# Expert gate and up biases from per-tile columns on ScalarE and VectorE, and the last chunk's output accumulated in the expert banks

**Trace summary.** One profiled execution on the slowest core, in us unless ns is written; L12 is line 12 of the kernel. 1 busy time (PEld: TensorE's weight loads), 2 busy tenths in 40 slices (PEclk: granted clock), 3 DMA queues, 4 the chain that ended last, 5 costly groups with the idle time before them and its releaser, 6 DMA issues.

```text
span 1859.0 us, 30204 instructions
## 1 busy us (share of the span) xinstructions
PE 1601.1 (86%) x9676; PEld 1233.0 (66%) x9676; DVE 1322.5 (71%) x1894; ACT 1177.5 (63%) x2114; POOL 913.4 (49%) x789
## 2 busy tenths in 40 slices
PE   5847765886689998999989999899998999889985
PEld 2315543753476777877778777888778787687864
DVE  5866856787768866678666786767776577766793
ACT  1427745675567767577665777657776586765770
POOL 2135778777872553345533455434454345633440
PEclk8878978897789998999989999999999999999997
DMA  6248333443334766778666777778767777766872
GB/s 206 79 151 292 113 116 107 128 133 115 107 108 117 170 157 152 154 166 182 148 149 151 174 171 160 159 152 180 166 146 178 149 153 170 168 139 148 184 144 53
DMA packets 249592, 278.74 MB, mean 150 GB/s; under 512 B 99115, under 2 KB 201996, under 8 KB 248460
## 3 DMA queue, kind: packets, MB, share of 16 engines
q1 hardware_dynamic: 189260, 187.89, 37.2%
q0 software_dynamic: 60176, 88.94, 24.0%
HBM read 178.19 MB, written 107.05 MB: 153 GB/s over the span
## 4 chain that ended last, share of the span: by engine, by line
PE 53%; POOL 14%; issue 12%; DVE 9%; DMA 5%; ACT 5%; SPq 1%; POOLq 0%; DVEq 0%; ACTq 0%
PE p_gu L1524 11%; POOL slot_store L512 9%; PE p_u L1497 7%; PE p_h L1485 7%; PE p_xd L1536 5%; DVE h L1177 4%; PE p_side L1381 3%; DMA out_y<-y_rows,token_of 3%; PE p_side L1440 3%; PE p_side L1370 3%; PE p_xd L1506 3%; PE p_gu L1516 2%; DVE y L1187 2%; PE p_side L1346 1%; POOL sp_back L479 1%
## 5 line engine op out<-in xcount | busy, mean ns | idle before, releaser
L540 POOL DMA_INDIRECT out_y<-y_rows,token_of x144 | 226.5, 1573 | 571.0 <-ACT y_rows L806 501.2
L787 ACT ACTIVATE decay_sb<-delta,a_neg 128x512 f32<-128x512 f32 x512 | 365.9, 717 | 116.1 <-DVE h L1177 115.4
L1497 PE MATMUL p_u<-ident,u_area 128*128 128x128 f32 x2048 | 328.8, 287 | 102.9 <-DVE h L1177 75.1
L1177 DVE TENSOR_TENSOR_SCAN h<-decay_sb,h_kept,p_u 128x512 f32<-128x512 f32 x256 | 321.8, 1272 | 130.8 <-PE p_u L1497 95.3
L1177 DVE TENSOR_TENSOR_SCAN h<-decay_sb,p_u 128x512 f32<-128x512 f32 x256 | 306.5, 1212 | 144.4 <-PE p_u L1497 102.8
L1497 PEld LDWEIGHTS p_u<-ident,u_area 128*128 128x128 f32 x2048 | 254.0, 147 | 192.1 <-DVE h L1177 73.9
L778 ACT ACTIVATE u_area<-du,bcT 128x512 f32<-128x512 f32 x512 | 356.1, 712 | 0.3
L1187 DVE SCALAR_TENSOR_TENSOR y<-p_h,bcT,y 128x512 f32<-128x512 f32 x512 | 355.0, 735 | 1.3 <-PE p_h L1485 0.9
L1485 PE MATMUL p_h<-ident,h 128*128 128x128 f32 x2048 | 311.1, 286 | 27.4 <-DVE y L1187 25.9
L1524 PE MATMUL p_gu<-area 128*128 128x128 f32 x2304 | 304.2, 283 | 0.8 <-DMA area<-in_expert_w 0.8
L512 POOL DMA_INDIRECT slot_store<-row_ring,slot_of x256 | 258.2, 1008 | 75.1 <-issue 75.1
(11 more groups left out here) (172 smaller groups left out, 1788.7 us busy)
## 6 DMA issues: line engine op xcount, KB each, us to landing
area<-in_expert_w SPq DMA_DIRECT2D x288, 384.0 KB, 4.2
row_ring<-slot_store SPq DMA_DIRECT2D x144, 256.0 KB, 4.6
x_row<-row_store SPq DMA_DIRECT2D x8, 580.0 KB, 6.5
slot_store<-spare_row SPq DMA_DIRECT2D x1, 4640.0 KB, 17.8
row_ring<-row_store SPq DMA_DIRECT2D x8, 580.0 KB, 4.8
w_col<-slot_store SPq DMA_DIRECT2D x288, 0.5 KB
odd_sum<-spare_row SPq DMA_DIRECT2D x1, 4224.0 KB, 36.0
area<-in_x SPq DMA_DIRECT2D x8, 512.0 KB, 4.9
```

The source lines that it names most:

```text
L540: pool.indirect_dma_start((io["out"], odd_sum)[j][:, :], bass.IndirectOffsetOnAxis(ap=token_of[:, k, j:j + 1].bitcast(U32), axis=0), y_row ...
L787: act.activation(decay_sb[:, g % 2, :], delta[c % 2][:, g, :], ACT.Exp, scale=a_neg[:, s * G + g:s * G + g + 1])\
L1177: dve.tensor_tensor_scan(h[n % 2][:, g, :], decay_sb[:, g % 2, :], p_u[g % 2][:, :], initial, ALU.mult, ALU.add).then_inc(S["scan"], 1)
L1497: mm = pe.transpose(p_u[g % 2][:, t * P:(t + 1) * P], u_area[:, slot, g * P:(g + 1) * P], ident[:, :])
```

**Starting point.**

| | before |
|---|---|
| median of 3 runs | 1857.15 us (1853.41 to 1860.2) |
| the profiled execution | 1860.82 us, its span 1859.0 us |
| PE busy (matmuls) | 1601.1 us, 86% |
| DVE busy | 1322.5 us, 71% |
| ACT busy | 1177.5 us, 63% |
| POOL busy | 913.4 us, 49% |

**Computes.**

```python
x = x + mamba(xn) + moe(xn)          # xn = layernorm(x)
# mamba: in_proj, conv of 4 taps, silu, delta = softplus(...), then for 512 channels and 16 states
h = exp(delta * A) * h + delta * B * x_in
y = sum_over_states(h * C) + D * x_in
mamba = (y * silu(z)) @ out_proj_w.T
# moe: 32 experts, 8 for each token, width 128
gate = silu(xn @ Wg[e] + bg[e])
up = xn @ Wu[e] + bu[e]
routed = sum_over_chosen(weight * ((gate * up) @ Wd[e] + bd[e]))
moe = routed + shared_expert(xn)
```

**Patch.** The two matmuls that put the biases of a pair into p_gu are taken out. Before the steps, two matmuls make one bias column for each of the 288 tiles, and ScalarE keeps three tables of them: gate, half the gate, and up. The tanh now takes its bias from a column and is issued per tile; VectorE adds 1 to the tanh in an operation of its own, and each of the two products is issued per tile, with the bias column added in it.

The last chunk's output no longer goes through p_side. It is accumulated in the two p_gu banks: the parts that don't need y come first, y is turned in the p_u banks, and the output matmuls of one group stand behind the turning of the next one.

Besides, SHARE changes in three places, some small tiles now lie in z_gate, and within the steps several pieces of work stand earlier or later in the queues.

```diff
-SHARE = (8, 7, 8, 8, 8, 8, 8, 8, 8, 8, 7, 8, 8, 8, 8, 8)
+SHARE = (8, 7, 6, 8, 8, 8, 8, 8, 8, 8, 8, 5, 8, 8, 8, 8)
...
+            def keep_bias():
+                act.wait_ge(S["bias_made"], 2)
+                act.activation(gate_bias[:, :], p_gu[0][:, 0:TILES], ACT.Copy).then_inc(S["bias_kept"], 1)
+                act.activation(half_gate_bias[:, :], p_gu[0][:, 0:TILES], ACT.Copy, scale=0.5).then_inc(S["bias_kept"], 1)
+                act.activation(up_bias[:, :], p_gu[1][:, 0:TILES], ACT.Copy).then_inc(S["bias_kept"], 1)
+
             def gate(q):
                 act.wait_ge(S["gu"], q + 1)
-                wait(act, S["gated"], q - 1)
-                act.activation(gate_tanh[q % 2], p_gu[q % 2][:, 0:2 * NI], ACT.Tanh, scale=0.5).then_inc(S["gate_tanh"], 1)
+                wait(act, S["gated"], 2 * (q - 1))
+                for j in range(2):
+                    act.activation(gate_tanh[q % 2][:, j * P:(j + 1) * P], p_gu[q % 2][:, j * P:(j + 1) * P], ACT.Tanh,
+                                   scale=0.5, bias=half_gate_bias[:, 2 * q + j:2 * q + j + 1]).then_inc(S["gate_tanh"], 1)
...
             def gated_up(q):
-                dve.wait_ge(S["gate_tanh"], q + 1)
-                dve.scalar_tensor_tensor(out=gated[q % 2], in0=gate_tanh[q % 2], scalar=1.0, in1=p_gu[q % 2][:, 0:2 * NI],
-                                         op0=ALU.add, op1=ALU.mult).then_inc(S["gated"], 1)
-                dve.wait_ge(S["gated"], q + 1)
+                dve.wait_ge(S["gate_tanh"], 2 * (q + 1))
+                dve.tensor_scalar(gate_tanh[q % 2], gate_tanh[q % 2], 1.0, None, ALU.add).then_inc(S["gate_sig"], 1)
+                dve.wait_ge(S["gate_sig"], q + 1)
+                for j in range(2):
+                    mine, tile = slice(j * P, (j + 1) * P), 2 * q + j
+                    dve.scalar_tensor_tensor(out=gated[q % 2][:, mine], in0=p_gu[q % 2][:, mine],
+                                             scalar=gate_bias[:, tile:tile + 1], in1=gate_tanh[q % 2][:, mine],
+                                             op0=ALU.add, op1=ALU.mult).then_inc(S["gated"], 1)
+                dve.wait_ge(S["gated"], 2 * (q + 1))
                 wait(dve, S["down"], q - 1)
-                dve.tensor_tensor(hid[q % 2], gated[q % 2], p_gu[q % 2][:, 2 * NI:4 * NI], ALU.mult).then_inc(S["hid"], 1)
+                for j in range(2):
+                    mine, tile = slice(j * P, (j + 1) * P), 2 * q + j
+                    dve.scalar_tensor_tensor(out=hid[q % 2][:, mine],
+                                             in0=p_gu[q % 2][:, 2 * NI + j * P:2 * NI + (j + 1) * P],
+                                             scalar=up_bias[:, tile:tile + 1], in1=gated[q % 2][:, mine],
+                                             op0=ALU.add, op1=ALU.mult).then_inc(S["hid"], 1)
...
             def gate_up(q, j):
                 if j == 0:
                     pe.wait_ge(S["xgT"], q + 1)
-                    wait(pe, S["hid"], q - 1)
-                    both = expert_of[:, 2 * q:2 * q + 2].rearrange("e (t o) -> e t o", o=1).broadcast_to([2 * NE, 2, P])
-                    for i in range(2):
-                        pe.matmul(p_gu[q % 2][:, i * 2 * NI:(i + 1) * 2 * NI], expert_b[:, i * NI:(i + 1) * NI], both,
-                                  start=(i == 0), stop=False, skip_group_check=True)
+                    wait(pe, S["hid"], 2 * (q - 1))
+                    if q < 2:
+                        pe.wait_ge(S["bias_kept"], 3)
...
+            def bias_columns():
+                pe.wait_ge(S["tile_expert"], 1)
+                for i in (0, 1):
+                    pe.matmul(p_gu[i][:, 0:TILES], expert_b[:, i * NI:(i + 1) * NI], expert_of[:, :], start=True,
+                              stop=True).then_inc(S["bias_made"], 1)
...
+            begin_last_out()
             for t in range(TT):
                 turn_h(ALL_STEPS - 1, t)
-            for s, place_no in sorted(table):
-                beside(table, CHUNKS, s, place_no)
+            for g in range(G):
+                if g == 0:
+                    pe.wait_ge(S["y"], TT * ALL_STEPS)
+                wait(pe, S["last_z"], g - 1)
+                turn_last_y(g)
+                if g >= 1:
+                    last_out(g - 1)
+            last_out(G - 1)
...
+            def add_last_out(half):
+                pool.wait_ge(S["last_out"], half + 1)
+                pool.wait_ge(S["added0"], 16 * adds_before_out[CHUNKS - 1, half])
...
@@ the steps on TensorE: where gate_up(first, 0), turn_u(n, 3) and others stand
                 if down_pair(n - 1, 1) is not None:
                     down(down_pair(n - 1, 1))
+                if first is not None:
+                    gate_up(first, 0)
                 turn_u(n, 2)
                 if first is not None:
-                    gate_up(first, 0)
                     gate_up(first, 1)
...
+                turn_u(n, 3)
                 beside(table, c, s, 2)
-                turn_u(n, 3)
...
@@ the steps on VectorE: add_y(n - 1, 2) and add_y(n - 1, 3) stand apart, before the last scan
                 scan(n, 2)
+                if n >= 1:
+                    add_y(n - 1, 2)
                 if gu_pair(n, 0) is not None:
                     gated_up(gu_pair(n, 0))
                 beside(table, c, s, 2)
+                if n >= 1:
+                    add_y(n - 1, 3)
                 scan(n, 3)
-                if n >= 1:
-                    add_y(n - 1, 2)
-                    add_y(n - 1, 3)
```

More of the change, by code:

```diff
@@ L103, in build_program @@
         tile_expert = sb("tile_expert", [1, TILES], I32)
+        up_bias = sb("up_bias", [P, TILES])
+        gate_bias = sb("gate_bias", [P, TILES])
+        half_gate_bias = sb("half_gate_bias", [P, TILES])
         minus_half = sb("minus_half", [P, TT])
@@ L120, in build_program @@
         rstd = sb("rstd", [P, 2, TT])
-        logits = sb("logits", [P, TT, NE])
         top = sb("top", [P, TT, TOPK])
[L123 to L126, removed]
         aff_sum = sb("aff_sum", [P, TT])
@@ L138, in build_program @@
         z_gate = sb("z_gate", [P, G, T])
+        logits, without_top, aff_e, aff = [z_gate[:, 0, i * P:(i + 1) * P].rearrange("p (t e) -> p t e", e=NE)
+                                           for i in range(4)]
+        aff_top = z_gate[:, 1, 0:P].rearrange("p (t e) -> p t e", e=NE)
         scratch = sb("scratch", [P, G, T])
@@ L223, in build_program @@
             counted tot scan_mask upto before r_count r_int r_tiles r_tf r_cum r_before r_first r_next r_end r_valid
-            place0 place1 place masked slots slot_of spare spare_d spare_m bounds bound_t bound_cols past_upto
+            place0 place1 place masked slots slot_of spare spare_d spare_m bounds bound_t bound_cols past_upto bias_made bias_kept
             expert_of eid tile_expert
-            filled got xnT past_in past_out x_taken conv0 conv conv_tanh xs_sig xs2 z_tanh z_gate sh_tanh sh_sig
-            sp_abs  sp_e sp_back sp_rest sp_added sp_ln delta du du_t yz o_tok
+            filled got past_in past_out conv0 conv conv_tanh xs_sig xs2 z_tanh sh_tanh sh_sig
+            sp_abs  sp_e sp_back sp_rest sp_added sp_ln delta du
             uT u decay scan hT y h_kept
-            x_turned xgT gu gate_tanh gated hid down y_rows""".split()
+            last_yT last_z last_filled last_out x_turned xgT gu gate_tanh gate_sig gated hid down y_rows""".split()
         S = {n: sem("s_" + n) for n in names}
@@ L272, in kinds_of @@
             kinds = set()
-            if c >= 1:
+            if 1 <= c < CHUNKS:
                 kinds.add("post")
@@ L405, in load_pair @@
                   .then_inc(S_no[k], 16)
-            keep_rows(0)
             load_x(4)
             load_x(5)
+            keep_rows(0)
             load_x_row(0)
@@ L547, in add_pair @@
                 add_tile(2 * q + 1)
+            def add_last_out(half):
+                pool.wait_ge(S["last_out"], half + 1)
+                pool.wait_ge(S["added0"], 16 * adds_before_out[CHUNKS - 1, half])
+                first = (CHUNKS - 1) * T + 2 * half * P
+                target = io["out"][first:first + 2 * P, :].rearrange("(t p) d -> p t d", p=P)
+                pool.dma_start(target, o_tok[half], accum_op=ALU.add).then_inc(S["added0"], 16)
             def add_odd_sum():
@@ L565, in _ @@
             make_rstd(4)
+            make_rstd(5)
             number_rows(2)
             number_rows(3)
-            make_rstd(5)
             make_rstd(6)
@@ L586, in _ @@
                     keep_h(n - 1)
+                beside(table, c, s, 1)
+                spread_some(n)
                 if down_pair(n - 1, 1) is not None:
                     add_pair(down_pair(n - 1, 1))
-                beside(table, c, s, 1)
                 if down_pair(n, 0) is not None:
                     add_pair(down_pair(n, 0))
-                spread_some(n)
                 beside(table, c, s, 2)
             add_odd_sum()
-            add_out(0)(CHUNKS - 1)
```

(87 more changed lines are left out.)

**Effect.** The edit saved 3.2% of the run time.

| | before | after |
|---|---|---|
| median | 1858.68 us (1853.41 to 1861.64, 4 runs) | 1799.33 us (1791.71 to 1800.63, 4 runs) |
| ratio to before | | 0.9675, 95% interval 0.9639 to 0.9711 |
| profiled execution | 1860.82 us, span 1859.0 | 1798.54 us, span 1796.7 |

What follows compares the result with a forecast made beforehand. The prediction took TensorE to bound the expert steps, busy over 95%. Gains of 46 us there and 5 at the end, less 1 for the bias columns, made 50 us: 1857 to 1807 us, range 1780 to 1845.

Steps and rivals of the forecast that it cites:

- The 70 us of matmuls lie in the queue that sets the pace: Expert steps, TensorE: two bias matmuls removed per pair, 0.49 us a pair, 70 us over 144 pairs, all in the pacing queue.
- Two thirds of them, 46 us, remain after the work added on VectorE and ScalarE: Expert steps: TensorE waits for VectorE's scans, so part of the 70 us returns as waits; 46 us counted as gain.
- The added work is 65 us on VectorE and 23 on ScalarE: Pairs' work: split tanh adds 0.16 us a pair on ScalarE; four half products and an addition add 0.45 on VectorE.
- The moved pieces and the new SHARE count nothing: Pieces moved within the queues and the new SHARE: counted as no gain and no loss.
- The end gives 5 us: Last output: first add leaves some 6 us earlier, the second must wait for it to land; 5 us gain counted.
- The bias columns cost 1 us before the steps: Before the steps: making the bias columns costs about 1 us.
- The way to a slower time, about 1870 us, VectorE's longer work going onto the loop of the scans: Expert steps: VectorE's 65 us lengthen the scan loop in full, removed matmuls only filled waits; chance of slower 0.09.

**Why the prediction came out right, and where its steps were wrong.**

The forecast was 1807 us (1780 to 1845) and the measured time 1799.33 us, 59.4 us less than before where 50 were forecast. The main cause is the one that was named: TensorE sets the pace of the expert steps and is spared two matmuls in each of 144 pairs. With these matmuls left out and nothing in their place the kernel went from 1854.93 to 1805.19 us. The removal together with the work that replaces it, the bias part, is worth some 32 of the 59.4 us, the other changes together 26. That the total came out near is in part luck, for two errors cancel: the bias part was counted at 46 us, and of the other changes the moved pieces and SHARE, counted as nothing, are worth some 20 us.

- *The 70 us of matmuls lie in the queue that sets the pace.* Right in kind: in the expert steps TensorE was busy for over 95% of the time. Leaving them out took 49.7 us off, 71% of their busy time.
- *Two thirds of them, 46 us, remain after the work added on VectorE and ScalarE.* Too high: this term was mis-sized. The two thirds are about what the bare removal gives, and the added work costs once more. With the added work alone, the bias matmuls kept and constants in place of the bias columns, the kernel took 1876.37 against 1854.93 us, 21 us longer. Both together give 28 us, with the price of the columns themselves left open; the bias part measured 32 us, by the intervals 23 to 41, beside the other changes (ratio 0.9675 with it, 0.9844 without).
- *The added work is 65 us on VectorE and 23 on ScalarE.* Too low. A product of 128 columns was estimated at 0.26 us and took 0.347, the addition at 0.25 and took 0.409 in the mean, a tanh at 0.27 and took 0.362. Operations that follow each other overlap a little, so busy time tells more: the operations of a pair keep VectorE busy for 1.63 us against 0.83 before, 0.80 us more or 115 us in 144 pairs, and ScalarE for 0.62 against 0.38 us, 35 us in all. The halves alone were well estimated: with a constant in place of the column a product took 0.286 us, and a tanh without one 0.273. The column operand was left out of the count.
- *The moved pieces and the new SHARE count nothing.* This was the wrong step. With everything but the bias part the kernel took 1828.83 us, 26 us less than before, and the end accounts for only 6 to 9 us of it. In its trace 13.2 us come in the expert steps and 9.1 before step 38; of the latter some is chance, since that point moved by 5.6 us with no edit ahead of it. The other changes also seem to decide what the bias part is worth. Put into the old kernel it took only 16 us off (1838.62 against 1854.93), 19 by the ratio. Of what it gains more in the new kernel, about half is idle time of TensorE and half is that the same matmuls ran at a higher granted clock, 0.98 in the expert steps against 0.97. TensorE's waits for scans don't explain it, for the bias part raised them alike, from 17.3 to 42.3 us in the old kernel and from 8.4 to 32.8 us in the new.
- *The end gives 5 us.* From the last product to the second add it went from 17.5 to 8.6 us, so the mechanism holds and is larger. Some of it is the clock: before, the first 12 matmuls behind that product ran at a granted clock of 0.50, the lower level of 1.2 GHz, and took 5.7 us, where the last 12 took 3.1 us at the upper. From step 123 to the end the gain is 6.5 us (75.1 to 68.6).
- *The bias columns cost 1 us before the steps.* No trace can show 1 us here. With the bias part alone step 38 began at 581.7 us, as before, but it moved by 5.6 us in a run with no edit ahead of it.
- *The way to a slower time, about 1870 us, VectorE's longer work going onto the loop of the scans.* It exists but is smaller: 21 us for the added work alone, not the whole of VectorE's extra time, and the removal is worth more than twice that. The 1870 us don't follow from their own terms either: 1857 with 65 us more, nothing from the matmuls and 4 us from the end and the start is 1918.

One part of the change costs time. VectorE's third and fourth additions to y were moved ahead of the pair's products and of the last scan; before them VectorE waited 39.4 us for TensorE between 590 and 1700 us, 0.2 before the change. With VectorE's order put back the kernel took 1787.47 us, ratio 0.9614 (0.9592 to 0.9636) against 0.9675 (0.9639 to 0.9711). These intervals all but touch, but two more kernels with VectorE's old order, and another engine's, were no slower than the kernel after (0.9601 and 0.9638).

Which engine's order brings the gain in the steps stays open. With the order of a step put back on all four engines the ratio was 0.9754 (that kernel also left out 16 matmuls at its end); with VectorE's and ScalarE's put back 0.9601, with VectorE's and TensorE's 0.9638. Either GpSimd's, new in both of these, is what counts, or ScalarE's and TensorE's are each enough. GpSimd's wasn't tried alone, nor was SHARE.

**What to carry to other kernels.**

Where one engine is busy for 95% and two others for 70%, price both sides of a shift: what the removal gives by itself, and what the added work costs by itself, from durations of the very form that will run, constants and columns told apart. Work that is shifted onto a second engine changes when that engine comes back to its other jobs, so the order of the queues should be judged with it: the same shift was worth some 19 us in one order and some 32 in another, a difference that the spread of the runs leaves between 2 and 25 us. And moving a piece earlier in a queue pays only if its input is there; if not, everything behind it waits.

**What the runs showed of the hardware.**

A column operand has a price of its own. On ScalarE a tanh of 128x128 from a bank took 273 ns without a bias column and 362 ns with its bias in one, 89 ns more. By the Trainium skill, "ScalarE: Activation LUTs", section "What ACT_TABLE_LOAD costs", each such pointer operand adds about 93 ns; the traces agree within 4 ns. On VectorE the product of 128x128 took 286 ns with a constant and 347 ns with a column, 61 ns more.

VectorE's addition over 256 columns in SBUF has a median of 285 ns and a mean of 403 ns over its 144 executions; 22 of them took over 400 ns, the longest 1982. In 20 of the 22 GpSimd ran a product or a copy at the same time, and 18 of them ended 0.15 to 0.16 us after a product of GpSimd. Of the 122 others 5 ran beside one too and took 0.28 to 0.36 us. One of the long ones, on the timeline of the kernel after (start, duration):

```profile
632.61 0.75 DVE L1208 SCALAR_TENSOR_TENSOR y<-p_h,bcT,y 128x512 f32<-128x512 f32 x1 [0.55 <-PE p_h L1551]
632.76 1.85 POOL L473 TENSOR_TENSOR xs<-xs,scratch 128x512 f32<-128x512 f32 x1
633.28 1.49 DVE L1213 TENSOR_SCALAR area<-area 128x256 f32<-128x256 f32 x1
633.98 0.82 POOL L565 COPY h_kept<-h 128x4 f32<-128x4 f32 x1
```

The addition takes 1.49 us where the median is 0.28, and ends 0.16 us after GpSimd's product. The Trainium skill, "SBUF — State Buffer", section "Terms", says that VectorE and GpSimd share a pair of ports that one instruction locks for its whole length, the other being blocked. The 18 that end behind a product agree with that; the 5 short ones show that not every overlap costs time.

The granted clock sets part of the end. With TensorE's and VectorE's order old, the last 41.6 us had a granted clock of 0.71, and from step 123 to the end it took 73.0 us; with ScalarE's and VectorE's old it was 0.87 and 67.9 us. The windows of the last 41.6 us, first the one, then the other (busy us of PE, PEld, DVE, ACT and POOL, then the granted clock, the DMA share and GB/s):

```profile
1750.00:1791.60 41.60, 25.21 (x101) 17.28 (x100) 12.81 (x16) 2.64 (x4) 2.44 (x2) 0.71 0.32 57
```

```profile
1738.40:1780.00 41.60, 22.71 (x126) 16.44 (x124) 18.37 (x23) 6.73 (x11) 2.44 (x2) 0.87 0.49 92
```

In the former the 16 matmuls that open the last output ran at a granted clock of 0.50, the lower level of 1.2 GHz, a pair of them starting every 1.15 us, in the latter every 0.63 us at 1.00. They stand ahead of the last turning of h, and VectorE waited 8.05 us for it where it waited 2.76 in the latter. That is 5 of the 11.6 us by which the spans of these two kernels differ (1791.6 and 1780.0).
